# Windowed cross-attention with a quantised feed-forward: score matmuls over two batches, and the main halves of v's diagonal filled by DMA

## The diff under test

The scores of both batches of a pair come from one matmul over 128 rows: the weights are `q_diag` of both batches, and the moving operand is a new block-diagonal `k_diag` with 32 columns per batch, which four DMAs per step fill from `k_parts`. `q_diag` has one buffer in place of two, filled in two halves of the blocks. The main half of `v_diag` is zeroed once and then filled by four DMAs for each half of the blocks, in runs of 16 bytes; VectorE's multiplies write the rest half alone. The order of `probs` within a bank changes with the scores, and the constants' scratch gets memory of its own.

```diff
--- before.py
+++ after.py
         q32 = sb("q32", [P, T])
         k32 = sb("k32", [P, T])
-        q_parts = sb("q_parts", [P, PAIRS, 2, T], F16)
-        k_parts = [sb(f"k_parts{i}", [P, 2, PAIRS, TP], F16) for i in range(2)]
-        q_diag = [sb(f"q_diag{i}", [P, PAIRS, 2 * NU, H, QB], F16) for i in range(2)]
+        q_parts = sb("q_parts", [P, 2, PAIRS, 2, T // 2], F16)
+        k_parts = sb("k_parts", [P, 2, PAIRS, T], F16)
+        k_diag = [sb(f"k_diag{i}", [P, PAIRS, 2, 2, TP], F16) for i in range(2)]
+        q_diag = sb("q_diag", [P, 2, PAIRS * 2 * NU // 2, H, QB], F16)
...
-        v_parts = sb("v_parts", [P, 2, 2 * NU * KB], F16)
-        v_diag = sb("v_diag", [P, 2 * 2, NU, HH, NB, HD], F16)
+        v_parts = sb("v_parts", [P, 2, 2, 2, NU // 2 * KB], F16)
+        v_diag = sb("v_diag", [P, 2, 2, NU, HH, NB, HD], F16)
...
+        K_SPREAD = 16 * 2 * PAIRS
+        V_SPREAD = 16 * NB
...
-            return probs[:, k // 2, :, k % 2:NB:2, :]
+            return probs[:, k // 2, 4 * (k % 2):4 * (k % 2) + 4, :, :].rearrange("p u b w -> p (u b w)")
...
-            def spread_q(at, pr):
-                sp.wait_ge(q_rest, at.after(2, pr))
...
+            def spread_q(at, half):
+                sp.wait_ge(q_rest, at.after(2, 1))
+                if at.k == 0:
+                    sp.wait_ge(q_zeroed[half], 1)
+                else:
+                    sp.wait_ge(scored, at.shift(-1).after(8, 4 * half + 3))
                 for h in range(H):
...
+                    sp.dma_start(q_diag[h:P:H, half, :, h, :],
+                                 q_parts[h:P:H, half, :, :, :].rearrange("p q a (u t) -> p (q a u) t", t=QB)
+                                 ).then_inc(q_spread[half], 16)
+
+            def spread_k(at, pr):
+                sp.wait_ge(k_rest, at.after(2, pr))
+                if at.k < 2:
+                    sp.wait_ge(k_zeroed, at.k + 1)
+                else:
+                    sp.wait_ge(scored, at.shift(-1).before(8))
+                for b in range(2):
+                    rows = slice(b * C, (b + 1) * C)
+                    sp.dma_start(k_diag[at.par][rows, pr, b, :, LEFT:LEFT + T], k_parts[rows, :, pr, :]
+                                 ).then_inc(k_spread, 16)
+
+            def spread_v(at, part):
+                sp.wait_ge(v_main, at.after(2, part))
+                if at.k == 0:
+                    sp.wait_ge(v_zeroed, 1)
+                else:
+                    sp.wait_ge(valued, at.shift(-1).after(8, 4 * part + 3))
+                for b in range(NB):
+                    rows = slice(b * 32, (b + 1) * 32)
+                    sp.dma_start(v_diag[rows, part, 0, :, :, b, :].rearrange("p u h c -> p (u h) c"),
+                                 v_parts[rows, part, 0, :, :].rearrange("p f (n c) -> p (f n) c", c=HD)
+                                 ).then_inc(v_spread[part], 16)
...
                     if done2 and s in (2, 3):
                         store(at.shift(-2), s - 2)
+                    if cur and s == 2:
+                        spread_v(at, 0)
                     if nxt and more and s == 2:
                         load_x(at.shift(2))
-                    if nxt and s in (4, 5):
-                        spread_q(at.shift(1), s - 4)
-                    if nxt and more and s == 5:
+                    if nxt and s in (5, 6):
+                        spread_k(at.shift(1), s - 5)
+                    if nxt and s == 5:
+                        spread_q(at.shift(1), 0)
+                    if nxt and more and s == 6:
                         load_c(at.shift(2))
+                    if cur and s == 6:
+                        spread_v(at, 1)
                     if cur and s == 7:
                         load_residual(at)
+                    if nxt and s == 7:
+                        spread_q(at.shift(1), 1)
...
-                blocks = slice(part * NU // 2, (part + 1) * NU // 2)
-                src = v_parts[:, :, :].rearrange("p a (f u h c) -> p (a f) u h c", f=2, h=HH, c=HD)[:, :, blocks]
+                src = v_parts[:, part, 1, :, :].rearrange("p f (n c) -> p (f n) c", c=HD)
+                dst = v_diag[:, part, 1, :, :, :, :].rearrange("p u h b c -> p (u h) b c")
                 for b in batches:
-                    op = dve.tensor_scalar(v_diag[:, :, blocks, :, b, :], src, batch_of_row[:, b:b + 1], None, ALU.mult)
+                    op = dve.tensor_scalar(dst[:, :, b, :], src, batch_of_row[:, b:b + 1], None, ALU.mult)
...
             def scores(at, k):
-                octet, side = k // 2, k % 2
                 bank = ps_s[k % S_BANKS]
                 if k == 0:
...
+                    pe.wait_ge(k_spread, at.before(K_SPREAD) + K_SPREAD)
+                if k in (0, 4):
+                    pe.wait_ge(q_spread[k // 4], at.before(SPREAD) + SPREAD)
...
-                rows = slice(side * 64, side * 64 + 64)
-                for u in range(OCT):
+                for u in range(4):
+                    blk = 4 * k + u
                     for pr in range(PAIRS):
...
+                        cell = (u * PAIRS + pr) * 2 * KB
                         for qp, kp in ((0, 0), (0, 1), (1, 0)):
...
+                            last = pe.matmul(bank[:, cell:cell + 2 * KB].rearrange("p (b w) -> p b w", b=2),
+                                             q_diag[:, k // 4, (pr * 2 + qp) * NU // 2 + blk % (NU // 2), :, :]
                                              .rearrange("p h t -> p (h t)"),
...
+                                             k_diag[at.par][:, pr, :, kp, blk * QB:blk * QB + KB],
                                              start=False, stop=False, skip_group_check=True)
...
             def values(at, q):
                 if q in (0, NQ // 2):
                     pe.wait_ge(v_diag_ready, at.after(2, q // (NQ // 2)))
+                    pe.wait_ge(v_spread[q // (NQ // 2)], at.before(V_SPREAD) + V_SPREAD)
```

More of the change, by code:

```diff
@@ L169, in build @@
         w_rows = ff16[:, :, :].rearrange("p q t -> p (q t)").bitcast(F32).rearrange("p (n c) -> p n c", c=C)
-        scratch = v_diag[:, :, :, :, :, :].rearrange("p a u h b c -> p (a u h b c)")
+        tables_of = sb("tables_of", [P, 5376], F16)
+        scratch = tables_of[:, :]
         taken = [0]
@@ L231, in build @@
         q_zeroed = [sem(f"q_zeroed{i}") for i in range(2)]
-        q_spread = [sem(f"q_spread{i}") for i in range(PAIRS)]
+        q_spread = [sem(f"q_spread{i}") for i in range(2)]
+        k_zeroed = sem("k_zeroed")
+        k_spread = sem("k_spread")
         vt_ready = sem("vt_ready")
@@ L235, in build @@
         v_rest = sem("v_rest")
+        v_zeroed = sem("v_zeroed")
+        v_spread = [sem(f"v_spread{i}") for i in range(2)]
         v_diag_ready = sem("v_diag_ready")
@@ L270, in bank_of_probs, with zeros_of_q, zeros_of_k @@
         def bank_of_probs(k):
-            return probs[:, k // 2, :, k % 2:NB:2, :]
-        def zeros_of_q(par, pr):
-            return q_diag[par][:, pr, :, :, :].rearrange("p u h t -> p (u h t)").bitcast(F32)
+            return probs[:, k // 2, 4 * (k % 2):4 * (k % 2) + 4, :, :].rearrange("p u b w -> p (u b w)")
+        def zeros_of_q(half):
+            return q_diag[:, half, :, :, :].rearrange("p u h t -> p (u h t)").bitcast(F32)
+        def zeros_of_k(par):
+            return k_diag[par][:, :, :, :, :].rearrange("p q b a t -> p (q b a t)").bitcast(F32)
         def half_of_blocks(tile, part):
@@ L315, in store @@
                 sp.dma_start(x_row(at, out_v)[:, pr, :], x1[:, pr, :]).then_inc(stored[pr], 16)
-            def spread_q(at, pr):
-                sp.wait_ge(q_rest, at.after(2, pr))
[L319 to L323, removed]
-                for h in range(H):
-                    sp.dma_start(q_diag[at.par][h:P:H, pr, :, h, :],
-                                 q_parts[h:P:H, pr, :, :].rearrange("p a (u t) -> p (a u) t", t=QB)
-                                 ).then_inc(q_spread[pr], 16)
+            def spread_q(at, half):
[4 more added lines that the diff above has]
+                    sp.wait_ge(scored, at.shift(-1).after(8, 4 * half + 3))
+                for h in range(H):
+                    sp.dma_start(q_diag[h:P:H, half, :, h, :],
+                                 q_parts[h:P:H, half, :, :, :].rearrange("p q a (u t) -> p (q a u) t", t=QB)
+                                 ).then_inc(q_spread[half], 16)
@@ L373, in _ @@
             for pr in range(PAIRS):
-                spread_q(Step(0, 0), pr)
+                spread_k(Step(0, 0), pr)
+            for half in range(2):
+                spread_q(Step(0, 0), half)
             load(Step(0, 1))
@@ L399, in rest_of_q @@
                 pool.wait_ge(q_out, at.after(2, pr))
[L400 to L404, removed]
+                pool.tensor_tensor(q_parts[:, :, pr, 1, :], q32[:, :].rearrange("p (f t) -> p f t", f=2),
+                                   q_parts[:, :, pr, 0, :], ALU.subtract).then_inc(q_rest, 1)
             def rest_of_k(at, pr):
```

(63 more changed lines are left out.)

## The computation

```python
q = Wq @ layernorm(x) + bq;  k = Wk @ ctx + bk;  v = Wv @ ctx + bv      # per batch
k, v = pad(k, 8, 7), pad(v, 8, 7)                                       # along the positions
dots = einsum('bhdt,bhdtw->bhtw', q, k[window of 16]) * 8 ** -0.5
x = x + Wo @ einsum('bhtw,bhdtw->bhdt', softmax(dots), v[window of 16]) + bo
x = x + (fp16(layernorm(x) @ dequantised_W) + bias)
```

## The kernel as it stood

| | before |
|---|---|
| median of 3 runs | 383.37 us (381.31 to 383.67) |
| the profiled execution | 383.84 us, span 382.0 us |
| TensorE matmul busy | 319.2 us (84%), 5341 instructions |
| VectorE busy | 297.8 us (78%), 498 |
| ScalarE busy | 275.7 us (72%), 625 |
| GpSimd busy | 167.8 us (44%), 123 |
| DMA packets | 143956, of which 135060 are under 512 bytes |
| share of 16 DMA engines | 30.4% |
| mean granted TensorE clock | 0.914 |

### Profiler output for the unedited kernel

How to read it: one execution, slowest core, us unless ns; L and a number is a source line. 1 busy time by engine, 2 the same in 40 slices (tenths; PEclk the granted TensorE clock), 3 DMA queues, 4 the chain that set the end, 5 groups by cost and what they waited for, 6 DMA issues and landing times.

```text
span 382.0 us, 12960 instructions
## 1 busy us (share of the span) xinstructions
PE 319.2 (84%) x5341; PEld 218.8 (57%) x5341; DVE 297.8 (78%) x498; ACT 275.7 (72%) x625; POOL 167.8 (44%) x123
## 2 busy tenths in 40 slices
PE   0846669889988998899599998899889989797934
PEld 0314235766675667666486667566756676664621
DVE  5227997998789978996849898988899789977433
ACT  3832445889788977897658959896889778558531
POOL 4490363367254715472435625571547154304000
PEclk9985566989999999999959999999999999689978
DMA  3563135313610454046402362246202610101101
GB/s 124 132 47 113 57 21 36 113 57 26 90 57 30 99 41 116 3 119 45 120 2 86 49 77 73 66 66 60 93 29 43 45 57 3 58 3 55 58 0 55
DMA packets 143956, 23.14 MB, mean 61 GB/s; under 512 B 135060, under 2 KB 135192, under 8 KB 143900
## 3 DMA queue, kind: packets, MB, share of 16 engines
q1 hardware_dynamic: 143900, 22.31, 30.4%
HBM read 13.91 MB, written 4.19 MB: 47 GB/s over the span
## 4 chain that ended last, share of the span: by engine, by line
PE 37%; DVE 34%; issue 12%; ACT 12%; SPq 2%; DMA 2%; POOL 0%; DVEq 0%; ACTq 0%; POOLq 0%
DVE v_diag L677 10%; PE ps_s L898 9%; PE ps_m L953 6%; PE ps_o L937 5%; DVE row_max L683 4%; PE ps_m L876 4%; PE ps_t L921 4%; DVE row_sum L689 3%; DVE pt L699 3%; DVE stats L638 3%; PE ps_m L967 3%; ACT att L570 3%; PE ps_m L870 2%; PE ps_s L908 2%; ACT pt L559 2%
## 5 line engine op out<-in xcount | busy, mean ns | idle before, releaser
L420 POOL TENSOR_TENSOR probs<-probs,inv_sum 128x1024 f32<-128x1024 f32 x32 | 61.3, 1914 | 76.8 <-DVE inv_sum L695 76.7
L898 PE MATMUL ps_s<-k_parts,q_diag 64*128 64x32 f16 x3072 | 88.5, 175 | 6.4 <-issue 6.4
L898 PEld LDWEIGHTS ps_s<-k_parts,q_diag 64*128 64x128 f16 x3072 | 82.1, 94 | 19.9 <-issue 19.9
L937 PEld LDWEIGHTS ps_o<-pt,v_diag 128*128 128x128 f16 x1536 | 53.8, 100 | 43.4 <-issue 30.0
L543 ACT ACTIVATE probs<-ps_s 128x512 f32<-128x512 f32 x64 | 38.3, 599 | 53.9 <-PE ps_s L908 53.7
L937 PE MATMUL ps_o<-pt,v_diag 128*128 128x64 f16 x1536 | 58.1, 196 | 16.6 <-DVE v_diag L677 6.8
L677 DVE TENSOR_SCALAR v_diag<-v_parts,batch_of_row 128x2048 f16<-128x2048 f16 x64 | 64.6, 1041 | 9.1 <-PE ps_o L937 9.0
L570 ACT ACTIVATE att<-ps_o 32x128 f32<-32x128 f32 x256 | 67.7, 265 | 5.3 <-PE ps_o L937 3.0
L683 DVE TENSOR_REDUCE row_max<-ps_s 128x16 bf16<-128x512 f32 x64 | 42.8, 670 | 22.0 <-PE ps_s L898 20.8
L414 POOL TENSOR_TENSOR v_parts<-vt,v_parts 128x1024 f16<-128x1024 f32 x16 | 36.8, 2301 | 42.9 <-ACT v_parts L535 42.9
L699 DVE TENSOR_TENSOR pt<-ps_t,pt 128x512 f16<-128x512 f32 x64 | 43.6, 682 | 12.8 <-ACT pt L559 12.7
(11 more groups left out here) (88 smaller groups left out, 398.0 us busy)
## 6 DMA issues: line engine op xcount, KB each, us to landing
x_sb<-in_x SPq DMA_DIRECT2D x8, 512.0 KB, 3.6
c_sb<-in_ctx SPq DMA_DIRECT2D x8, 512.0 KB, 3.9
q_diag<-q_parts SPq DMA_DIRECT2D x128, 32.0 KB, 2.4
xr_sb<-in_x SPq DMA_DIRECT2D x8, 512.0 KB, 3.4
result<-x SPq DMA_DIRECT2D x16, 256.0 KB, 2.1
x<-in_L_ffn_qweight SPq DMA_DIRECT2D x4, 256.0 KB, 4.2
bias_sb<-in_L_ffn_bias SPq DMA_DIRECT2D x1, 128.0 KB
ff<-in_L_xattn_Wq SPq DMA_DIRECT2D x1, 32.0 KB
```

Source lines behind the costliest of these rows:

```text
L420: pool.tensor_tensor(src, src, inv_sum[:, o % 2, :].unsqueeze(2).broadcast_to([P, CELLS, KB]), ALU.mult).then_inc(normed, 1)
L898: last = pe.matmul(bank[:, cell:cell + KB], q_diag[at.par][rows, pr, qp * NU + blk, :, :] .rearrange("p h t -> p (h t)"), k_parts[at.par][ ...
L937: last = pe.matmul(ps_o[:, cell:cell + 64], v_diag[:, vp * 2 + half, 4 * q + j, :, :, :] .rearrange("p h b c -> p (h b c)"), pt[:, q % 2, ...
```

## A guess before measuring

TensorE was taken to bound the steady stretch (43.3 of 46.0 us busy). Its 3.8 us less per step, about a third given back, left some 2.5 us in each of eight steps, 20 us: 364 us, range 350 to 394.

## On the chip

The kernel now needs 5.8% more time.

The change makes the kernel slower: 403.82 us (402.74 to 408.62, 4 runs) against a median of 383.12 us. The ratio, estimated from all runs and not from the two medians, is 1.058 (95% interval 1.052 to 1.064).

A forecast was written before the change was run, and what follows sets the result against it.

The forecast's parts named there:

- What TensorE gains: Score matmuls on TensorE: 3072 of 64 rows become 1536 of 128 rows, 88.5 to 58.1 us, 30.4 us less.
- What VectorE gains: Masked multiplies of v's diagonal on VectorE: they halve from 64.6 to about 32.3 us.
- What of it reaches the end: Whole kernel: TensorE's 3.8 us a step, about a third given back, leaves some 2.5 us in eight steps, 20 us.
- What the queue costs: Sync engine's queue: v adds 17 us a step; some 34 us in a step of 36 to 37 us just fits.
- fixed part: Issue of each transfer on the sync engine's queue: 0.36 us, a plain store's time, taken not to grow with runs.
- its rival: Sync queue: issue grows fully with runs, 3.2 us per v transfer, queue 42 us, kernel near 405 us; slower's chance 0.22.
- a share near 0.9 in the DMA engines: DMA engines during the stretches with v transfers: busy share near 0.9, from 0.60 before the change.

## Review

### Why the prediction was wrong

**What TensorE gains: right.** The forecast was that 3072 score matmuls over 64 rows become 1536 over 128 rows at the price of the values matmuls of the same form, 30 us less of TensorE's busy time. With the score part of the change alone (`v_diag` written as before) they took 59.6 us in place of 88.5 us, 29 us less. In the changed kernel it was 24.5 us.

**What VectorE gains: right in kind, a little less than forecast.** The masked multiplies were to fall from 64.6 to 32.3 us; they fell to 36.5 us.

**What of it reaches the end: right.** The forecast was some 20 us, the rest given back to ScalarE and the handovers between the engines, for a step of 36 to 37 us and a time of 364 us. With the eight v transfers of a step left out, so that the values' main products run on zeros, and all else of the change in place, the kernel took 360.5 us against 383.8 us, and its shortest steps were 37.2 us. The score part of the change alone, with VectorE writing both halves of `v_diag` as before, gave 368.0 us, so relieving VectorE is worth some 7.5 us of time, for multiplies that are 23 us shorter in the one than in the other (39.7 and 62.5 us).

**What the queue costs: wrong, and it decided the sign.** The prediction took 0.36 us, the issue time of a plain store, as a fixed part of every transfer, and the remainder of a q transfer's 0.8 us as the part that grows with the runs; so it came to 2.1 us for a v transfer of 4096 runs, 17 us a step, and a queue of 34 us that just fits. That fixed part is the step that failed: in a train of transfers it doesn't show. A q transfer of 1024 runs takes 0.67 us in the median, which makes 10.4 ns a run if the 16 engines share the runs evenly, 64 each; a v transfer of 4096 runs takes 2.54 us in the median, and 2.9 us when the delay that it puts on the loads behind it is counted (0.43 to 2.53 us and 0.37 to 2.51 us), 256 runs on each engine at 9.9 to 11.3 ns. Four times the runs cost 3.8 times the issue time, so the part that doesn't grow with the runs is under 0.1 us by these two medians, and not 0.36.

That makes 23.1 us a step for v, 14.9 for q where 12.8 was forecast, 2.6 for k and 2.5 for the rest: 43.1 us in a step of 43.9 us, where 34 was forecast; of the 9 us of error 6 are v's. The prediction had named this as its rival (25.5 us for v, a queue of 42 us, a kernel of 405 us), and that is what happened. That its time fits to about 1 us is partly luck: v cost less than the rival had it (2.9 us a transfer for 3.2) and q more (14.9 us for 12.8). The weight given to a slower kernel, 0.22, was small for a sum that hung on one unproven term.

The trace of the kernel before had no train of longer transfers, so it could not decide between the two prices; it did show that the store stands alone in the queue while the q transfers follow each other, which makes the store a poor measure of a fixed part in a train. The forecast of a share near 0.9 in the DMA engines was too high as well: during two groups of v transfers (127.10 to 136.40 us and 150.70 to 160.30 us) it was 0.74 and 0.85.

**The main cause of the outcome** is the number of runs of v's transfers: 262144 runs of 16 bytes on top of 131072 of 32 bytes. Their issuing fills the sync engine's queue (43.1 us in a step of 43.9 us), and q and k reach the score matmuls late: TensorE stood idle before these for 38.0 us (20.3 us for k, 17.7 us for q), against 6.4 us before the change. Three numbers show it. Without those transfers the kernel took 360.5 us. With the same bytes in half as many runs it took 360.0 us. With them issued from ScalarE's queue instead, so that the sync engine had nothing to do with them, it took 413.6 us, and the q transfers of the sync engine stretched from about 7.5 to 11 us for eight. So a limit lies behind the two queues, in what they share. That it is the DMA engines themselves, and nothing that feeds them, fits their shares of 0.73 to 0.86 but was not shown by itself.

The v part alone, put on the kernel before, took 400.1 us against 382.2 us, a ratio of 1.048 where the whole change has 1.058: with v's transfers in place, the score part gains nothing, where alone it gained 15.8 us. Why the v part alone costs 18 us is shown only in part. Its queue needed 40.0 us against a step of 39.2 us, which by itself is 0.8 us a step, and 60% of the chain that ended last was TensorE, at a mean granted clock of 0.888; one step of 50.6 us held a wait of 3.62 us for late q transfers and one of 5.70 us that stays open.

The Trainium skill, in "DMA: Bandwidth & Descriptors", section "Issuing engines are not separate DMA queues", says that transfers started by different engines run on the same 16 DMA engines. The run with v on ScalarE's queue agrees: its q transfers took 11.6 and 10.9 us for eight, in place of 7.6 and 7.3 us, though no v transfer stood in their queue, and the kernel took 413.6 us against 403.8 us.

### What to carry to other kernels

Price a strided on-chip transfer by its runs: count runs over the 16 DMA engines, take the time per run from a long train of like transfers in the trace, and add up the whole queue for one period of the pipeline, beside the busy times of the compute engines. With clear slack the transfers cost nothing (32.7 us of queue in a step of 39.1 us: the time of the kernel without them). Near the period they do harm before the sum reaches it: with 40.0 us of queue in 42.6 us the kernel with the v part alone lost 18 us, in part because transfers that are needed soon stand behind long ones. What helps is fewer and longer runs, not another issuing engine: the same bytes in 32-byte runs took 360.0 us, though in a layout that doesn't give the right values, and no kernel with right values and such runs was tried. Of the kernels that leave nothing out, the fastest is the one with the score part alone, 368.0 us.

### What the runs showed of the hardware

The cost of a run hardly depended on its length between 16 and 32 bytes. By the issue times it was 9.9 ns for each engine at 16 bytes (2.54 us for 256) and 10.4 ns at 32 bytes (0.67 us for 64), if the engines share the runs evenly. The Trainium skill, in "DMA: Bandwidth & Descriptors", section "Measured", gives about 10.5 ns per packet as the floor of small loads from HBM that GpSimd issues. These transfers within SBUF, issued by the sync engine and read from issue times, come out at nearly the same figure.

Part of a transfer's price is booked on the next one. The first v transfer of a group was issued in about 0.65 us and the later ones in 2.5 to 3.4 us; the single load of x behind them took 2.53 us, and 0.43 us where no v transfer stood before it. So an issue time in these runs tells as much of the transfers ahead as of the transfer itself.

A full queue of short runs did not bring the share of the DMA engines to 1: it was 0.73 with one queue and 0.86 with two. An estimate from the pages of the profiles would explain it. The v transfers add 263168 packets and 125.3 us of engine time (64.9% of 400.9 us, less 37.5% of 359.8 us without them), which is 7.6 ns a packet; in runs of 32 bytes it is 7.9 ns (55.9% of 357.8 us, less the same, for 132096 packets). A packet of 7.6 ns in every 10 ns or so is a share of about three quarters. What passes in the rest of the 10 ns no run shows.

Idle time seems to have cost TensorE some of its clock as well: the mean granted clock was 0.914 before, 0.881 after, 0.944 with the score part alone. After an idle stretch of 4.9 us the 24 values matmuls took 1.46 us (at 201.49 us of the changed kernel's TensorE timeline), and 0.86 us some 10 us later (at 211.47 us). How much of the 20 us the clock makes was not separated from the waits that bring it down.
